# A new order of instructions on every engine and DMA queue of a cross-attention, self-attention and expert kernel

## The diff under test

The instructions and their waits stay as they are. The two shared tables and the rules for slots go; in their place come a table of places for the first batch, one for the second, one for batches 2 to 6 and one for the last, and a list of places (`WHEN`) for each kind of step outside the batches: constants, clearing of buffers, dispatch steps, expert tiles. So the order changes on all engines and on the DMA queue. `[N]` in the text is the N-th entry of a list, from 0.

```diff
 PERIOD = 122.515
-PLACE = {
-    True: (-114.397, ((112.239, 0.7762), (54.717, 0.9729), (49.174, 1.0), (49.456, 1.0), (49.81, 1.0), (50.208, 1.0),
-        (50.542, 1.0), (50.942, 1.0))),
...
-AT = {
-    "M": (-35.071, -29.755, -18.793, -17.857),
-    "sc": (0.463, 3.585, 12.293, 13.643, 34.99, 37.934, 64.395, 68.671),
-    "sh": (4.857, 29.787, 76.968, 92.309),
-    "em": (12.39, 60.344, 87.093, 101.362),
-    "pw": (34.075, 84.523, 94.018, 108.513),
...
+FIRST = {
+    "M": (-63.3819, -45.1835, -35.4511, 13.9585),
+    "sc": (17.8076, 65.2426, 74.6362, 92.1636, 97.8147, 114.2641, 130.3866, 137.0127),
+    "sh": (33.4396, 112.0546, 129.2247, 173.358),
+    "em": (79.1197, 123.3986, 169.7204, 182.2307),
+    "pw": (115.4786, 131.7281, 177.8827, 184.2418),
...
+AT = (FIRST, SECOND) + (STEADY,) * (B - 3) + (LAST,)
+WHEN = {
+    "clear": (-41.4187, -23.2976, 219.6397),
+    "fetch_w1": (1201.3624, 1208.7411, 1257.3055, 1272.4123, 1333.5621, 1364.7894, 1386.4675, 1390.9356,
+        1408.3074, 1420.8358, 1428.2827, 1428.2927, 1446.2901, 1446.3001, 1458.8504, 1489.1833, 1524.6015,
+        1537.819, 1551.6497, 1553.025, 1579.2265, 1590.1422, 1590.1522, 1609.8694, 1622.4887, 1627.9381,
...
+    "fetch_w2": (1144.3072, 1157.5401, 1315.922, 1344.1943, 1375.7665, 1383.0416, 1391.9489, 1409.3326,
+        1421.1587, 1427.5802, 1433.4998, 1444.2362, 1447.7313, 1469.9748, 1502.7153, 1514.0696, 1537.8914,
+        1549.4556, 1566.8911, 1574.7086, 1580.0182, 1607.0693, 1612.3936, 1622.7517, 1627.3095, 1629.4578,
...
 def due(b, kind, n=0):
-    first, shift, stretch = PLACE[kind in X_PART][0], *PLACE[kind in X_PART][1][b]
-    return b * PERIOD + first + shift + stretch * (AT[kind][n] - first)
+    return b * PERIOD + AT[b][kind][n]
...
-T0, SLOT_US = 1209.0, 7.4
-
-
-def slot_due(n, at=0.0):
-    return T0 + n * SLOT_US + at
...
             def clear():
-                yield due(0, "sh", 0) + 1e-4
+                at = iter(WHEN["clear"])
+                yield next(at)
                 gp.memset(qs[:, :, :].bitcast(F32), 0.0)
                 gp.memset(kd[:, :, :].bitcast(F32), 0.0)
-                yield due(0, "em", 0) + 1e-4
+                yield next(at)
                 gp.memset(ks[:, :, :].bitcast(F32), 0.0).then_inc(p_set, 1)
...
             def fetch_w1():
+                at = iter(WHEN["fetch_w1"])
                 for n in range(ETILES):
-                    yield FETCH_DUE[n] if n < 2 else slot_due(n - 2, 5.3)
+                    yield next(at)
                     pool.wait_ge(weights_listed, 1 if n < FULL else 2)
                     if n > 1:
                         pool.wait_ge(l1_full, 2 * n - 2)
...
             def fetch_w2():
+                at = iter(WHEN["fetch_w2"])
                 for n in range(ETILES):
-                    yield FETCH_DUE[n] + 0.3 if n < 2 else slot_due(n - 1, 7.6)
+                    yield next(at)
                     pool.wait_ge(weights_listed, 1 if n < FULL else 2)
                     if n > 1:
                         pool.wait_ge(l2_full, n - 1)
```

More of the change, by code:

```diff
@@ L51 @@
 PERIOD = 122.515
[L52 to L55, removed]
-}
-PLACE = {
-    True: (-114.397, ((112.239, 0.7762), (54.717, 0.9729), (49.174, 1.0), (49.456, 1.0), (49.81, 1.0), (50.208, 1.0),
-        (50.542, 1.0), (50.942, 1.0))),
-    False: (127.259, ((49.312, 1.0), (49.634, 1.0), (49.914, 1.0), (50.272, 1.0), (50.654, 1.0), (51.027, 1.0),
-        (51.179, 1.0012), (50.529, 1.0177))),
-}
@@ L65 @@
-AT = {
[L66 to L75, removed]
-    "M": (-35.071, -29.755, -18.793, -17.857),
-    "VW": (8.379, 9.674, 14.478, 26.74),
-    "xt": (-3.405, 6.853, 17.334, 47.323),
-    "sc": (0.463, 3.585, 12.293, 13.643, 34.99, 37.934, 64.395, 68.671),
[L80 to L83, removed]
[23 rows of a table removed]
-    "VWo": (7.332, 8.061, 21.936, 32.146),
[26 rows of a table removed]
-    "st_x": (-15.912, 3.065),
[38 rows of a table removed]
+FIRST = {
+    "M": (-63.3819, -45.1835, -35.4511, 13.9585),
+    "Mo": (7.958, 21.6825, 29.065, 38.3813),
+    "st_x": (-102.2941, -13.7406),
[14 rows of a table added]
+    "VWo": (104.566, 123.5912, 123.6012, 134.5308),
+    "xf": (-128.2518, -71.7293),
+    "mg": (112.4268, 141.6173, 170.1745, 184.9478),
+    "th": (113.3967, 147.8279, 174.3618, 185.1607),
+    "m_": (121.1338, 151.554, 179.0624, 185.3333),
+    "sh": (33.4396, 112.0546, 129.2247, 173.358),
+    "em": (79.1197, 123.3986, 169.7204, 182.2307),
+    "ex": (100.8822, 126.891, 144.2162, 167.8062),
+    "hs": (99.9205, 123.5294, 171.7446, 182.4754),
+    "s1_": (134.5915, 165.226, 182.3284, 189.2158),
+    "dn": (139.6991, 167.6519, 183.1024, 193.0056),
+    "rd": (144.6452, 168.9838, 183.2896, 194.1397),
+    "pw": (115.4786, 131.7281, 177.8827, 184.2418),
+    "pT": (128.2222, 128.7962, 140.6506, 143.7247, 168.7261, 169.2732, 181.8941, 191.1095),
+    "po": (136.8482, 136.8582, 146.2162, 157.186, 166.6319, 167.6395, 181.0405, 184.0498),
+    "av": (135.5704, 167.7914, 179.5059, 200.3168),
+    "x1_": (167.1243, 185.3584, 190.5871, 206.8886),
+    "yb": (169.9014, 185.8095, 199.3468, 208.6856),
+    "ya": (173.5509, 186.6449, 201.0224, 210.079),
+    "ys": (114.1018, 139.5309, 228.2482, 237.7594),
+    "yn": (154.6012, 179.95, 194.3302, 199.6115),
+    "yt": (159.0161, 194.91, 208.7861, 211.0662),
+    "yf": (133.3794, 183.518, 207.108, 210.9327),
+    "ho": (164.9149, 194.311, 199.728, 200.4564),
+    "yy": (146.4996, 180.2069, 215.4022, 235.0399),
+    "yo": (179.8566, 184.2983, 225.6443, 243.1787),
+    "ps": (171.2974, 174.6343, 177.4629, 202.5991, 227.7113, 244.0249),
+    "sl": (193.909, 203.1066, 260.4211, 262.5834),
+    "sk": (191.3629, 215.9004, 246.1763, 271.0151),
+    "pl": (218.1303, 218.3428, 220.4642, 230.0889, 233.2645, 238.0926),
+    "proj": (217.4923, 219.8456, 221.9321, 225.7429, 227.7654, 238.8513),
[62 rows of a table added]
+}
@@ new lines @@
+SECOND = {
+    "klk": (-85.6088,),
+    "klv": (47.4185,),
+    "xl": (-216.7824, -125.6064),
+    "M": (16.6742, 17.5793, 17.5893, 34.1332),
+    "Mo": (16.6259, 19.4045, 32.2876, 41.0576),
+    "st_x": (51.8099, 65.257),
[14 rows of a table added]
+    "VWo": (75.1278, 81.0774, 114.0635, 118.7338),
+    "xf": (46.8978, 62.5819),
+    "mg": (87.8798, 105.0051, 141.0664, 158.7566),
+    "th": (88.1293, 109.0309, 143.1614, 160.0364),
+    "m_": (89.1609, 109.9783, 147.159, 160.2956),
+    "sh": (63.7924, 108.3885, 141.6253, 168.0506),
+    "em": (97.5301, 125.2179, 148.7751, 171.7053),
+    "ex": (86.0015, 121.1707, 131.756, 159.5332),
+    "hs": (102.3082, 141.5224, 167.238, 181.7471),
+    "s1_": (100.0067, 114.3794, 151.0178, 166.2954),
+    "dn": (103.2228, 123.6431, 153.5701, 166.7533),
+    "rd": (105.813, 124.2634, 154.2697, 169.7386),
+    "pw": (115.958, 141.7921, 169.6264, 189.9562),
+    "pT": (109.5264, 109.9373, 133.836, 133.846, 156.2933, 156.6179, 169.3926, 169.4026),
+    "po": (122.574, 126.5084, 139.5098, 141.7214, 159.9843, 161.2109, 169.0602, 170.3159),
+    "av": (115.2329, 153.5428, 163.3286, 171.6619),
+    "x1_": (124.9541, 156.6568, 168.937, 173.7),
+    "yb": (142.2075, 162.012, 169.4696, 174.3485),
+    "ya": (145.5477, 166.3424, 171.2252, 175.3109),
+    "ys": (145.9374, 149.997, 170.2753, 219.1477),
+    "yn": (152.0238, 170.8142, 174.5402, 188.0976),
+    "yt": (153.3284, 172.8689, 180.8294, 193.5741),
+    "yf": (148.5347, 187.1785, 192.0237, 193.3313),
+    "ho": (155.3054, 172.4754, 181.8791, 196.4294),
+    "yy": (154.2146, 168.5683, 208.2753, 236.3406),
+    "yo": (170.4806, 190.8775, 213.6784, 261.4429),
+    "ps": (161.1485, 164.3392, 192.6664, 223.3685, 235.5528, 238.1145),
+    "sl": (193.9278, 216.2865, 239.874, 258.8504),
+    "sk": (164.6965, 177.5189, 241.6611, 260.2596),
+    "pl": (205.0869, 209.4576, 219.6144, 227.7863, 228.208, 237.4533),
+    "proj": (207.2741, 208.0242, 223.8693, 223.8793, 227.407, 238.8683),
[62 rows of a table added]
+}
@@ new lines @@
+STEADY = {
+    "klk": (-99.0908,),
+    "klv": (-14.4549,),
+    "xl": (8.7049, 24.7743),
+    "M": (15.2703, 17.5665, 34.8029, 39.5303),
+    "Mo": (30.5504, 31.4232, 38.2273, 39.2336),
+    "st_x": (39.9388, 54.3721),
[14 rows of a table added]
+    "VWo": (62.004, 62.014, 82.6985, 85.1037),
+    "xf": (63.3584, 78.3587),
+    "mg": (70.2765, 97.1272, 137.195, 157.4437),
+    "th": (72.801, 98.4823, 140.6459, 157.66),
+    "m_": (78.9555, 100.2512, 142.7169, 159.303),
+    "sh": (81.3698, 95.5451, 116.792, 154.283),
+    "em": (83.6965, 101.2847, 151.3252, 168.0272),
+    "ex": (84.1637, 98.7137, 115.7193, 154.6132),
+    "hs": (89.1891, 107.7021, 151.8463, 175.1791),
+    "s1_": (89.9908, 107.3093, 151.2315, 164.7095),
+    "dn": (91.0093, 117.1853, 152.0425, 165.9832),
+    "rd": (92.0118, 120.1389, 152.3833, 167.0627),
+    "pw": (100.3871, 133.8801, 154.6915, 179.3298),
+    "pT": (101.373, 102.5334, 125.6524, 128.6228, 154.231, 154.8153, 166.7871, 169.7094),
+    "po": (103.1973, 105.1602, 141.5047, 144.8611, 156.2948, 159.4126, 167.9136, 168.1662),
```

(185 more changed lines are left out.)

## The program it belongs to

```python
x = x + xattn(layernorm(x), ctx)              # scores 512 x 64 per head, top 32 kept, softmax, @ values, @ Wo
x = x + ffn(layernorm(x))
# ffn:
hn = layernorm(x); q, k, v = hn @ wq + bq, hn @ wk + bk, hn @ wv + bv
o = softmax(q @ k.T / 4) @ v                  # 16 heads of 16, 512 keys
x = x + o @ wo + bo
hn2 = layernorm(x)
idx = argmax(hn2 @ gate_w + gate_b)           # one of 8 experts for each token
return x + (relu(hn2 @ w1[idx] + b1[idx]) @ w2[idx] + b2[idx])
```

## The kernel as it stood

| | |
|---|---|
| time, median of 3 runs | 1359.22 us (1358.85 to 1367.31) |
| the profiled execution | 1361.64 us, span 1359.9 us |
| TensorE matmul busy | 1279.9 us, 94% of the span |
| VectorE busy | 951.7 us, 70% |
| ScalarE busy | 855.3 us, 63% |
| GpSimd busy | 642.7 us, 47% |
| mean granted clock of TensorE | 0.980 |

### Its profile

How to read it: one execution, slowest core, us unless ns; L and a number is a source line. 1 busy time by engine, 2 the same in 40 slices (tenths; PEclk the granted TensorE clock), 3 DMA queues, 4 the chain that set the end, 5 groups by cost and what they waited for, 6 DMA issues and landing times.

```text
span 1359.9 us, 27238 instructions
## 1 busy us (share of the span) xinstructions
PE 1279.9 (94%) x7170; PEld 923.3 (68%) x7170; DVE 951.7 (70%) x6175; ACT 855.3 (63%) x2061; POOL 642.7 (47%) x777
## 2 busy tenths in 40 slices
PE   6878899999999999999999999999879999999997
PEld 5445566567566656756666675764735899999996
DVE  3887997996998799699879969982563345322221
ACT  2434497787868878796886978787666422222221
POOL 2557454456355345634635562471210555555552
PEclk9998899999999999999999999999898999999999
DMA  5210751554185176328517533743772464346552
GB/s 194 85 56 16 171 94 34 133 126 94 64 164 95 40 148 133 81 75 153 101 34 181 101 78 91 150 90 92 155 162 93 144 217 152 117 139 234 183 180 77
DMA packets 103138, 160.66 MB, mean 118 GB/s; under 512 B 34178, under 2 KB 57352, under 8 KB 98632
## 3 DMA queue, kind: packets, MB, share of 16 engines
q1 hardware_dynamic: 86760, 106.52, 35.4%
q0 software_dynamic: 16224, 52.40, 11.4%
HBM read 161.82 MB, written 46.53 MB: 153 GB/s over the span
## 4 chain that ended last, share of the span: by engine, by line
PE 68%; DVE 11%; ACT 3%; issue 3%; POOL 2%; DMA 2%; SPq 0%; DVEq 0%; ACTq 0%; POOLq 0%
PE fr L687 21%; PE xs L687 14%; PE xs L982 10%; PE ob L1000 10%; PE ob L888 7%; DVE over L1411 2%; PE xs L690 2%; ACT pt L1157 2%; PE fr L690 2%; DMA xyf<-xy_d 2%; DVE nhi L1322 1%; DVE nh L1325 1%; DVE lo L1324 1%; DVE lo L1321 1%; ACT over L1167 1%
## 5 line engine op out<-in xcount | busy, mean ns | idle before, releaser
L1157 ACT ACTIVATE pt<-fr 128x512 f32<-128x512 f32 x512 | 277.5, 619 | 30.6 <-PE fr L687 27.7
L1411 DVE CUSTOM_DVE_ANT_0 over<-fr,over 128x256 f32<-128x256 f32 x512 | 198.9, 418 | 80.7 <-ACT over L1167 73.5
L1167 ACT ACTIVATE over<-fr 128x256 f32<-128x256 f32 x512 | 180.0, 391 | 62.0 <-PE fr L687 54.1
L687 PE MATMUL fr<-qs,ks 128*128 128x512 f32 x512 | 189.8, 455 | 4.0 <-DVE nmax L1411 1.4
L687 PE MATMUL fr<-ks,qs 128*128 128x256 f32 x512 | 173.3, 355 | 13.4 <-DVE nmax L1411 6.0
L1721 POOL TENSOR_TENSOR m<-m,e 128x1024 f32<-128x1024 f32 x32 | 75.8, 2370 | 185.0 <-DVE m L1347 185.0
L1226 ACT ACTIVATE mid<-xs,w1s 128x128 f32<-128x128 f32 x156 | 44.5, 368 | 164.0 <-PE xs L982 164.0
L982 PEld LDWEIGHTS xs<-znT,w1s 128*128 128x128 f32 x1248 | 145.3, 192 | 2.6 <-ACT znT L1214 0.8
L982 PE MATMUL xs<-znT,w1s 128*128 128x128 f32 x1248 | 146.6, 275 | 0.0
L687 PEld LDWEIGHTS fr<-qs,ks 128*128 128x128 f32 x512 | 88.0, 190 | 83.6 <-issue 49.7
L1000 PE MATMUL ob<-w2s,mid 128*128 128x256 f32 x624 | 142.4, 380 | 0.6 <-DVE ot L1657 0.6
(11 more groups left out here) (217 smaller groups left out, 2793.7 us busy)
## 6 DMA issues: line engine op xcount, KB each, us to landing
parts_d<-parts SPq DMA_DIRECT2D x32, 512.0 KB, 4.2
ks<-parts_d SPq DMA_DIRECT2D x128, 128.0 KB, 4.1
qs<-parts_d SPq DMA_DIRECT2D x128, 128.0 KB, 4.6
xy_d<-xy SPq DMA_DIRECT2D x32, 256.0 KB, 3.9
kd<-diff_d SPq DMA_DIRECT2D x128, 64.0 KB, 4.6
xyf<-xy_d SPq DMA_DIRECT2D x32, 256.0 KB, 4.5
rows_d<-row SPq DMA_DIRECT2D x32, 256.0 KB, 3.9
diff_d<-diff SPq DMA_DIRECT2D x16, 256.0 KB, 2.5
```

What stands on the lines that cost most here:

```text
L687: return pe.matmul(o, l, r, start=first, stop=last)
L1157: act.activation(pt[:, t % 2, h, :], fr_bank(b, "st", 16 * g + n)[:, :], ACT.Exp, scale=D ** -0.5)\
L1167: act.activation(over[:, (16 * g + n + 64 * b) % NREL, :], fr_bank(b, "fs", 16 * g + n)[:, S // 2:S], ACT.Relu)\
L1411: v.tensor_tensor_reduce(rest, fr_bank(b, "fs", 16 * g + n)[:, 0:S // 2], rest, 1.0, -BIG, ALU.add, ALU.max, nmax[:, g % 2, 4 * h + t:4 * ...
```

## Measured

Slower: a run takes 2.1% more time than it did.

The changed kernel took 1390.93 us (median of four runs, 1388.12 to 1394.88) beside 1363.16 us for the kernel before in the same comparison: a ratio of 1.0206, 95% interval 1.0153 to 1.0259, some 28 us slower. Its profiled execution took 1394.88 us, with a span of 1393.1 us and a mean granted clock of 0.975.

What follows compares the result with a forecast made beforehand. TensorE was taken to bound the kernel nearly everywhere, leaving gains in the fill and last batch. 1359 - 10 (early clearing) - 2 (clock) - 5 (last batch) + 3 (late w1) = 1345 us, range 1318 to 1366 us.

Steps and rivals of the forecast that it cites:

- The step that failed: Among the expert tiles: w2 fetches put ahead of the next w1 make w1 start later; counted as 3 us lost.
- 6.4 with 3.0 us: Expert tiles: w1 lands behind a transfer of 6.4 us instead of its own 3.0 us, only where tiles change expert.
- Fill: First batch, TensorE busy 27.79 of 40 us from 80 to 120 us: a better order wins 10 us and 2 us.
- 10 us from clearing buffers early: Fill: three clearings ahead of the first shift remove half to two thirds of TensorE's 17.3 us wait for m.
- 2 us of clock: Fill, granted clock 0.83 from 80 to 120 us: early clearing also removes an estimated 2 us of low clock.
- Last batch: From 852 to 975 us, TensorE idle 7.35 us: spreading score tiles among other work takes back 5 us.
- The way to a slower time that was written down: Middle batches and late w1 fetches lose, the fill gives back 10 us: 1372 us; slower by over 1% had 0.20.
- 15 us on the middle batches: Slower case: five middle batches, VectorE with little slack, lose 3 us each as one engine's order waits on another's.
- 8 us on late w1 fetches: Slower case, expert tiles: late w1 fetches cost 8 us, where the main forecast counted 3 us.

## Afterwards

### Why the prediction was wrong

The prediction was 1345 us, faster, within 1318 to 1366 us; the kernel took 1390.93 us, 2.06% more than the one before.

**The cause.** GpSimd issues its fetches in the order of its list, and the new list puts fetches and scatters that become ready late ahead of the w1 fetch (layer 1's weights) that TensorE needs next. The w1 of a tile that changes expert then starts late (in the worst case 8.6 us after its buffer was free) and lands after TensorE is ready. TensorE, which never waited for it in the tiles, waits 20.5 us in layer 1, and the stretch of the tiles grows by 33.8 us. With GpSimd's tile steps alone put back the kernel took as long as the one before (ratio 1.0001); with the other three engines' steps put back instead, it stayed at 1396.2 us in one run. The opposite edit, w2 issued ahead of w1 in the kernel before and nothing else, took 1399.0 us beside 1369.17 us.

**The step that failed** is the size of one term: 3 us for the w1 fetches that the new order puts behind a w2 fetch (layer 2's weights). The mechanism was named, even with an example, and priced as if a fetch could be late at little cost. With the tile steps of all engines put back, the rest of the change ran at 0.9939 of the kernel before, and with them new at 1.0206: the new order of the tiles cost 2.7%, some 36 us (0.0267 of 1363 us). GpSimd's part of it, by its steps alone put back, is 2.05%, some 28 us. Three things were not in the price.

First, the slack and the wait ahead of the issue. In the kernel before, a w1 buffer comes free in one case at 1272.20 us and the tile's matmuls begin at 1281.79 us, so 9.6 us are there for issue and transfer. Where that trace shows a landing, a fetch among the tiles landed within 6.5 us at most, which leaves 3 us. In the changed kernel's nine waits the w1 fetch went out 2.7 to 8.6 us after its buffer was free, held for the most part by a w2 fetch that waits for its own buffer, or by a scatter of the output that waits for the scatter before it to land (3.6 us ahead of the longest wait). In seven of the nine the fetch itself landed within 6.2 us, no later than in the kernel before: the late issue alone made these waits. The forecast priced only the landing, and compared 6.4 with 3.0 us, two medians that both include fetches that move nothing.

Second, two transfers at once. In the other two waits, 3.83 and 5.10 us, w1 landed 9.2 and 9.6 us after its issue; in the second it was issued 1.3 us after w2. The Trainium skill, "DMA: Bandwidth & Descriptors", section "Anatomy of one DMA — SWDGE (gpsimd) path", gives a DMA from this engine 2.0 us and 1 us for each 436 KB. By that an estimate for w1 (1.05 MB) is 4.4 us and for w1 and w2 (2.23 MB) together 7.1 us; the traces agree on the fixed part, with 2.1 us for a fetch that moves nothing, and are above it for the rest, with 5.5 to 6.5 us for a w1 issued ahead of its w2 in the kernel before and 9.6 us here. The median landing among the tiles rose from 2.9 to 5.1 us, but it tells little: with all four engines' tile steps put back it was 4.0 us, and layer 1 waited 1.4 us.

Third, TensorE had no idle time among the tiles (it was busy 50.00 of 50 us before), so no wait is made up later, and a wait also costs clock: after a wait of 5.10 us, 32 matmuls of layer 1 took 6.08 us, where they take 3.7 to 3.8 us elsewhere, and the granted clock was 0.92 to 0.93 from 1250 to 1345 us. Over all tiles layer 1 was busy 154.9 us, for 149.8 us with GpSimd's steps put back and 146.6 us in the kernel before. The Trainium skill, "TensorE: Matmul & The Clock Gate", section "What's actually happening", says that the lower clock is the default and activity lifts it; the trace agrees, the clock being 1.00 from 1100 to 1300 us in the kernel before, where TensorE was busy without a break.

**Fill: the gain came, too small and only in part where it was expected.** The forecast was 10 us from clearing buffers early, and 2 us of clock. TensorE's wait for the masked weights fell from 17.3 to 7.6 us in the changed kernel, but by 3.5 us with the clearing alone moved in the kernel before. The clock from 80 to 120 us stayed at 0.83. Less than the forecast reached the end: the clearing alone ran at 0.9947 of the time before (7 us), and the whole new order of the batches at 0.9939 (8 us). New waits in the same stretch, 4.7 us for ScalarE's pt, stand against it.

**Last batch: too high, and not separated.** The forecast was 5 us. From 852 to 975 us TensorE was busy 118.18 us for 115.65 us, 2.5 us better; later in that batch a wait of 5.6 us for a load of ks appeared. No run isolates this part.

**The way to a slower time that was written down** put 15 us on the middle batches and 8 us on late w1 fetches. The 15 us are not in the time: with the tile steps put back, the new order of the batches is part of a kernel that is 0.6% faster. Still, VectorE's row maxima of the first batch begin 10.0 us earlier in the changed kernel and those of the fourth 0.9 us earlier (152.6 for 162.6, 509.0 for 509.9 us). Whether the batches between lost the rest, or only do other work first, is not shown. The late w1 fetches that GpSimd's order makes were the main loss, at over three times the price given there: 28 us for 8.

**What stays open.** With GpSimd's steps alone put back, the tiles still took 301.8 us from first to last layer-1 matmul, and 290.4 us with all four engines put back. So the new order of TensorE, ScalarE and VectorE costs some 11 us more there, hidden while GpSimd is late. TensorE waits 5.8 us for rows in that run; which engine's order makes this was not tried. Nor was it separated how much of GpSimd's delay the scatters make: swapping w1 ahead of w2 in 17 pairs brought the time from 1.0206 to 1.011 of the kernel before, and what is left of GpSimd's order, scatters and row fetches among it, makes the other half.

### What to carry to other kernels

On a queue that issues in order, place each step by when it can start and by when its result is needed: one that waits for a late event must not stand ahead of one whose consumer has little slack. Price a late transfer by its deadline, not by its mean duration: the time from the buffer coming free to the consumer's start, less the landing time of a transfer that moves data, is all the delay that is free. What waits ahead of a step on its queue counts in that delay too. Where the consumer is busy 50.00 of 50 us, every us beyond that is lost, and the clock makes it more.

### What the runs showed of the hardware that was not expected

An indirect fetch that moves nothing still took GpSimd 1.0 us to issue and 2.1 us to land, so such a fetch is not free for the steps behind it. Issued behind two fetches that moved weights, one that moved nothing landed only after 7.8 us.

Profiled executions of the same batch order differ by more than its gain. Five kernels with the new order of the batches began their first layer-1 matmul at 1046.7 to 1054.4 us, and the kernel before and one that differs from it only among the tiles at 1052.0 and 1065.9 us. With the clearing alone moved, it began at 1056.3 us, later than before, though the timed runs are 0.5% faster; the granted clock from 852 to 1050 us was 0.92 there for 0.94. A gain of half a per cent is read from timed runs, not from where one profile reaches a landmark.
